# Attention exponentials in column halves, a third counts buffer in layer 0, and the last node network reordered by groups

**Trace summary.** The page is one execution under the profiler, slowest core; times in us unless marked ns, Lnnn a source line. Parts: engine busy times, 40 slices in busy tenths (PEclk is TensorE's granted clock), DMA queues, the critical chain, the costliest instruction groups (busy, mean ns, idle before and its releaser), DMA issues. The chain is left out here.

```text
span 3991.6 us, 69676 instructions
## 1 busy us (share of the span) xinstructions
PE 3291.9 (82%) x19240; PEld 2300.4 (58%) x19240; DVE 2851.5 (71%) x6145; ACT 1744.7 (44%) x3207; POOL 2368.8 (59%) x1789
## 2 busy tenths in 40 slices
PE   2899989886677886799996999969999677777764
PEld 1555555555344554577774777747777345555542
DVE  8677777745565775789896889968887456666634
ACT  1777777763454554443343343434333112222223
POOL 2677777777888883155554555545556317777730
PEclk9899999988778888899998999989999789999997
DMA  9633333343798997599996999969999415555550
GB/s 383 215 73 81 73 76 77 77 66 54 170 203 181 217 220 182 152 229 230 235 202 137 233 230 230 204 156 224 232 224 193 102 48 164 158 157 158 158 72 32
DMA packets 1185741, 649.33 MB, mean 163 GB/s; under 512 B 965298, under 2 KB 1143644, under 8 KB 1181980
## 3 DMA queue, kind: packets, MB, share of 16 engines
q1 hardware_dynamic: 1020748, 516.64, 52.7%
q0 software_dynamic: 164816, 130.66, 19.6%
HBM read 371.18 MB, written 112.08 MB: 121 GB/s over the span
## 5 line engine op out<-in xcount | busy, mean ns | idle before, releaser
L1268 POOL DMA_INDIRECT sums<-l_total,l_place x450 | 735.8, 1635 | 651.8 <-issue 373.8
L1101 PE MATMUL ps<-Thi 128*128 128x400 f16 x1600 | 566.0, 354 | 256.6 <-DVE l_L L1309 217.9
L1125 PE MATMUL ps<-Hhi,l_PThi 128*128 128x256 f16 x2500 | 682.2, 273 | 0.9 <-DMA l_PTlo<-l_elo 0.8
L1125 PE MATMUL ps<-Hlo,l_PThi 128*128 128x256 f16 x2500 | 682.2, 273 | 0.0
L1125 PE MATMUL ps<-Hhi,l_PTlo 128*128 128x256 f16 x2500 | 682.1, 273 | 0.0
L535 PE MATMUL ps<-prod,oh 128*128 128x512 f32 x880 | 514.4, 669 | 69.9 <-ACT prod L480 54.4
L299 POOL DMA_INDIRECT counts<-times,cell x280 | 508.0, 1814 | 103.8 <-issue 89.5
L1101 PE MATMUL ps<-Tlo,Thi 128*128 128x400 f16 x1600 | 565.3, 353 | 0.0
L1101 PE MATMUL ps<-Thi,Tlo 128*128 128x400 f16 x1600 | 562.2, 351 | 0.0
L417 POOL DMA_INDIRECT rows<-in_x_blocks,rec x440 | 424.2, 964 | 229.1 <-issue 125.7
L1828 POOL DMA_INDIRECT h_rows<-rows,h_sd x440 | 417.5, 949 | 176.0 <-issue 126.3
(11 more groups left out here) (242 smaller groups left out, 5816.9 us busy)
## 6 DMA issues: line engine op xcount, KB each, us to landing
l_L<-counts SPq DMA_DIRECT2D x100, 1600.0 KB
counts<-zeros SPq DMA_DIRECT2D x25, 1600.0 KB
counts<-l_L SPq DMA_DIRECT2D x25, 1600.0 KB, 6.0
l_ids<-in_ids SPq DMA_DIRECT2D x75, 384.0 KB
h_attr<-in_attr SPq DMA_DIRECT2D x220, 128.0 KB
l_attr<-in_attr SPq DMA_DIRECT2D x75, 192.0 KB
sums<-l_total,l_place POOLq DMA_INDIRECT x450
rows<-in_x_blocks,rec POOLq DMA_INDIRECT x440
```

The costliest lines, as they stand in the source:

```text
L1101: last = nc.tensor.matmul(ps[:, c % 4, 0:SC], T[a][:, t, q], T[b][:, t, cols], start=(t, a, b) == (0, 0, 0), stop=(t, a) == (1, 1))
L1125: last = nc.tensor.matmul(ps[:, 6 + k, 0:D], PT[a][:, k, t, :], HS[b][:, t, :], start=(t, a, b) == (0, 0, 0), stop=(t, a) == (W - 1, 1))
L1268: pool.indirect_dma_start(out=self.io["sums"], out_offset=bass.IndirectOffsetOnAxis(ap=place[:, k, q:q + 1], axis=0), in_=total[:, k, q, : ...
```

**Old kernel.**

| what | value |
| --- | --- |
| time of the profiled execution | 3993.32 us |
| its span in the trace | 3991.6 us |
| busy share: TensorE / VectorE / ScalarE / GpSimd | 82% / 71% / 44% / 59% |
| first and last exponential of attention start at | 1030.5 us and 3069.1 us |
| exponential over a window (128x3200), x100 | mean 2965 ns |
| high half over a window, x100 | mean 2860 ns |
| low half, a quarter window, x400 | mean 993 ns; 107.0 us of idle before them, 106.6 us of it for the high half |
| count scatters of GpSimd (line 299), x280 | 508.0 us busy, mean 1814 ns; 103.8 us of idle before them |
| first load of `layer3_nodes` issued at | 3857.03 us |
| 1100 to 1600 us: ScalarE's logarithm waiting for the load of counts | 113.2 us, 20 times, longest 21.8 us |

**Task.**

```python
# second layer: four rounds (in the kernel: "layer 0" to "layer 3" of attention)
for i in range(4):
    h_norm = h * rsqrt(sum(h * h, -1) + EPS)
    logits = betas[i] * sum(h_norm[src] * h_norm[dst], -1)
    m = segment_max(logits, dst)
    ex = exp(logits - m[dst])
    alpha = ex / (segment_sum(ex, dst)[dst] + EPS)
    h = relu(segment_sum(alpha[:, None] * h[src], dst))
...
# fourth layer, after the sum of the edges' messages (agg)
h = (1.0 + eps) * x + agg
h = relu(h @ W1 + b1) @ W2 + b2
h = relu((h - mean(h, 0)) * rsqrt(var(h, 0) + 1e-5) * gamma + beta)
out = layernorm(x + h)
```

**Modification.** Three things change.

1. In every layer the exponential and its high half are computed for columns 0 to 1599 and then for 1600 to 3199. Each half has its own partial sum, which VectorE adds. The low half's quarters 0 and 1 wait for the first half alone. The wait for the transposes of window w-2 moves ahead of the exponential.
2. In layer 0, `L` has three buffers; the load of window w waits for the exponential of window w-3. The tiles for edge sums, which layer 0 does not use, are not allocated there.
3. `layer3_nodes` is unrolled. `eps` is loaded first and the weights have their own semaphore; `AGG` is updated in place; TensorE transposes group g+2 and computes the first product of g+1 ahead of the second of g; `hT` and `gT` have two buffers; batch statistics follow each group; the relu after the batch norm is done in place over four windows; residual, layer norm statistics and the normalisation (now on ScalarE) are pipelined in fives, and the output of each five is stored once normalised.

```diff
-            L = self.sb(ctx, n + "L", [P, 2, NPAD])
+            L = self.sb(ctx, n + "L", [P, 2 if layer else 3, NPAD])
...
+            den_of = self.sb(ctx, n + "den_of", [P, 2, 2])
...
+            def buf(w, k):
+
+                return k if layer else w % 3
+
+            def half(h):
+
+                return slice(h * NPAD // 2, (h + 1) * NPAD // 2)
...
-                    wait_pos(sp, exp_ready, w - 1)
+                    wait_pos(sp, exp_ready, 2 * (w - 1 if layer else w - 2))
...
-                    sp.dma_start(L[:, k, :], table[bass.ds(at(w), 1), :, :]
+                    sp.dma_start(L[:, buf(w, k), :], table[bass.ds(at(w), 1), :, :]
...
-                    sp.wait_ge(e_high, w + 1)
+                    sp.wait_ge(e_high, 2 * (w + 1))
...
-                    nc.scalar.activation(Ex[:], L[:, k, :], ACT.Exp, bias=neg[:, k:k + 1],
-                                         accum_out=den[:, k:k + 1]).then_inc(exp_ready, 1)
-
-                def high(w, k):
-                    act.wait_ge(exp_ready, w + 1)
                     wait_pos(act, turned_in, 32 * (w - 1))
-                    nc.scalar.copy(parts[0][:, k, :], Ex[:]).then_inc(e_high, 1)
+                    for h in range(2):
+                        nc.scalar.activation(Ex[:, half(h)], L[:, buf(w, k), half(h)], ACT.Exp, bias=neg[:, k:k + 1],
+                                             accum_out=den_of[:, k, h:h + 1]).then_inc(exp_ready, 1)
+                        act.wait_ge(exp_ready, 2 * w + h + 1)
+                        nc.scalar.copy(parts[0][:, k, half(h)], Ex[:, half(h)]).then_inc(e_high, 1)
...
                 def low(w, k, part):
+                    if part * 2 % LOWS == 0:
+                        dve.wait_ge(e_high, 2 * w + part * 2 // LOWS + 1)
...
+                    t.link(dve, nc.vector.tensor_tensor(den[:, k:k + 1], den_of[:, k, 0:1], den_of[:, k, 1:2], ALU.add))
...
+                for g, (w, m) in enumerate(GROUPS):
+                    nc.vector.scalar_tensor_tensor(AGG[:, w:w + m, :], self.X[:, w:w + m, :], eps[:],
+                                                   AGG[:, w:w + m, :], ALU.mult, ALU.add).then_inc(h_ready, 1)
...
+                for c, (lo, m) in enumerate(CH):
+                    dve.wait_ge(r2, 2 * c + 2)
+                    for h in range(2):
+                        last = nc.vector.bn_stats(bst[:, h, c, :], Z[:, h, lo:lo + m])
...
+                for w in range(W):
+                    residual(w)
+                    if w:
+                        statistics(w - 1)
+                    if w and w % 5 == 0:
+                        variances(w // 5 - 1)
+                    if w >= 7 and w % 5 == 2:
+                        shifts(w // 5 - 1)
...
+                turns(0)
+                turns(1)
+                pe.wait_ge(weights_in, 96)
+                first(0)
+                for g in range(len(GROUPS)):
+                    if g + 2 <= last_group:
+                        turns(g + 2)
+                    if g + 1 <= last_group:
+                        first(g + 1)
+                    second(g)
...
+                for g in range(3):
+                    rectify(g)
+                for g in range(fives):
+                    root(g)
+                    if g + 3 <= last_group:
+                        rectify(g + 3)
+                    apply(g)
```

More of the change, by code:

```diff
@@ L905, in attention @@
         with ExitStack() as ctx:
-            L = self.sb(ctx, n + "L", [P, 2, NPAD])
+            L = self.sb(ctx, n + "L", [P, 2 if layer else 3, NPAD])
             floor, warm = self.sb(ctx, n + "floor", [P, 1]), self.sb(ctx, n + "warm", [P, 1])
             square_out = self.sb(ctx, n + "square_out", [P, 2, D])
[L909 to L915, removed]
+            if layer:
+                attr = self.sb(ctx, n + "attr", [P, 2, TABLES, MUL + 1])
+                ids = self.sb(ctx, n + "ids", [P, 2, TABLES * P], I32)
+                same = self.sb(ctx, n + "same", [P, 2, TABLES, P])
+                first = self.sb(ctx, n + "first", [P, TABLES, P])
+                total = self.sb(ctx, n + "total", [P, 2, TABLES, MUL + 1])
+                earlier, skip, spot = (self.sb(ctx, n + x, [P, 2, TABLES]) for x in ("earlier", "skip", "spot"))
+                place = self.sb(ctx, n + "place", [P, 2, TABLES], I32)
             Ex = self.sb(ctx, n + "E", [P, NPAD])
@@ L1134, in window_part @@
                     mix(w, k, turns)
-                pe.wait_ge(consts, 2)
+                pe.wait_ge(consts, 2 if layer else 1)
                 if layer == 0:
@@ L1249, in _ @@
                 nc.gpsimd.memset(floor[:], FLOOR).then_inc(consts, 1)
-                nc.gpsimd.memset(attr[:, :, :, MUL:MUL + 1], 1.0).then_inc(consts, 1)
+                if layer:
+                    nc.gpsimd.memset(attr[:, :, :, MUL:MUL + 1], 1.0).then_inc(consts, 1)
                 if layer == 0:
@@ L1308, in logit @@
                         dve.wait_ge(scored, NSC * w + c + 1)
-                        nc.vector.scalar_tensor_tensor(L[:, k, cols], ps[:, c % 4, 0:SC], betas[:, layer:layer + 1],
-                                                       L[:, k, cols], ALU.mult, ALU.add).then_inc(logits, 1)
+                        row = L[:, buf(w, k), cols]
+                        nc.vector.scalar_tensor_tensor(row, ps[:, c % 4, 0:SC], betas[:, layer:layer + 1], row,
+                                                       ALU.mult, ALU.add).then_inc(logits, 1)
                         if c < LOWS and before:
@@ L1315, in logit @@
                     dve.wait_ge(logits, NSC * (w + 1))
-                    t = Tally(chain, 0 if isinstance(w, int) and w == 0 else w * 3 - 2)
-                    t.link(dve, nc.vector.tensor_reduce(mx[:, k:k + 1], L[:, k, :], AX.X, ALU.max))
+                    t = Tally(chain, 0 if isinstance(w, int) and w == 0 else w * 4 - 3)
+                    t.link(dve, nc.vector.tensor_reduce(mx[:, k:k + 1], L[:, buf(w, k), :], AX.X, ALU.max))
                     nc.vector.tensor_scalar(neg[:, k:k + 1], mx[:, k:k + 1], -1.0, None,
@@ L1365, in invert @@
                 def invert(w, k):
-                    t = Tally(chain, w * 3 + (1 if isinstance(w, int) and w == W - 1 else 2))
+                    t = Tally(chain, w * 4 + (1 if isinstance(w, int) and w == W - 1 else 2))
                     wait_pos(dve, done, w - 1)
+                    t.link(dve, nc.vector.tensor_tensor(den[:, k:k + 1], den_of[:, k, 0:1], den_of[:, k, 1:2], ALU.add))
                     t.link(dve, nc.vector.reciprocal(rden[:, k:k + 1], den[:, k:k + 1]))
@@ L1920, in layer3_nodes @@
         nc, io, ps = self.nc, self.io, self.ps
-        loaded, eps1, h_ready, turned, moved = (self.sem("i_" + x) for x in ("loaded", "eps1", "h", "turned", "moved"))
+        first_in, weights_in = self.sem("i_first"), self.sem("i_weights")
+        eps1, h_ready, turned, moved = (self.sem("i_" + x) for x in ("eps1", "h", "turned", "moved"))
         z1, r1, z2, r2 = (self.sem("i_" + x) for x in ("z1", "r1", "z2", "r2"))
-        chain, bvar, bstd, coef, act_done, back, resid = (self.sem("i_" + x) for x in (
-            "chain", "bvar", "bstd", "coef", "act", "back", "resid"))
-        stored, bn_eps = self.sem("i_stored"), self.sem("i_bneps")
+        chain, bstats, bvar, bstd, coef = (self.sem("i_" + x) for x in ("chain", "bstats", "bvar", "bstd", "coef"))
+        rectified, back, resid, stats, var_ready, std_ready, shifted, written = (self.sem("i_" + x) for x in (
+            "rect", "back", "resid", "stats", "var", "std", "shifted", "written"))
+        inv_ready, stored, consts = self.sem("i_inv"), self.sem("i_stored"), self.sem("i_consts")
         CH = [(c, min(512, N - c)) for c in range(0, N, 512)]
+        last_group = len(GROUPS) - 1
+        fives = W // 5
         with ExitStack() as ctx:
@@ L1931, in layer3_nodes @@
             eps = sb("i_eps", [P, 1])
[L1932 to L1936, removed]
+            epsc = sb("i_epsc", [P, 1])
+            hT = sb("hT", [P, 2, 2, 512])
+            gT = sb("gT", [P, 2, 2, 512])
             Z = sb("Zi", [P, 2, NPAD])
@@ L1941, in layer3_nodes @@
             mul, shf = sb("i_mul", [P, 2]), sb("i_shf", [P, 2])
-            Y = sb("Yi", [P, W, D])
-            scalar_part, vector_begin, vector_part, written = self.norm_end(ctx, "last", Y)
+            st, mv, std, off = sb("i_st", [P, W, 6]), sb("i_mv", [P, W, 2]), sb("i_std", [P, W]), sb("i_off", [P, W])
             block = ctx.enter_context(nc.Block())
[L1946 to L1950, removed]
             @block.sync
             def _(sp):
+                sp.dma_start(eps[:], io["eps"].to_broadcast([P, 1])).then_inc(first_in, 16)
                 for name, tile in (("V1", V1), ("V2", V2)):
-                    sp.dma_start(tile[:], io[name].rearrange("(t p) n -> p t n", p=P)).then_inc(loaded, 16)
+                    sp.dma_start(tile[:], io[name].rearrange("(t p) n -> p t n", p=P)).then_inc(weights_in, 16)
```

(166 more changed lines are left out.)

19 lines of the change are left out of this document (5 added, 14 removed).

**Forecast.** It took layers 1 to 3 as TensorE-bound, layer 0 as a one-window loop limited by DMA traffic and scatters, the last node network as one chain; 35 + 37 + 3 = 75 us gained, so 3914 us, range 3888 to 3942.

**Outcome.** About level: a run takes 0.39% less time than it did.

The changed kernel takes 3970.95 us (median of 8 runs, 3960.87 to 3975.96) against 3986.94 us before (8 runs, 3977.87 to 3989.94): ratio 0.9961, 95% interval 0.9948 to 0.9975, so 16 us were gained and not 75. The profiled execution took 3963.99 us, its span is 3962.2 us.

The account below looks back on a forecast made before the run.

Parts of the forecast that it names:

- Halving the exponential there shortens only waits that TensorE does not feel: Layers 1 to 3 of attention: bound by TensorE at 16.7 us a window, so halving gives 3 us in all.
- the extra work of the halves: Layers 1 to 3, follow-up rival: halving costs only added work, about 0.5 us a window on ScalarE, 0.2 on VectorE; no chance given.
- a window's pace set by a loop through exponential, load into the freed buffer, logarithm, mask, maximum: Layer 0: this loop explains 25 us a window; without the load, 14.2; VectorE's own work would then allow 17 to 19.
- The 25 us from which the forecast started: Layer 0: window time before the change, read from the profile; set against 14.2 us it made the load worth about 10.8.
- a limit of 22 us a window by DMA traffic: Layer 0: DMA share is 0.97 at 25 us; at the 1.09 of layers 1 to 3 the same traffic needs 22.
- the scatters, worth 35 us after them: Layer 0: windows need GpSimd's scatters, ending near 1530 us, last load starting near 1570; gain about 35 us, not 24 x 6.
- The last node network, 37 us: `layer3_nodes`: 134 us as one chain; overlapped products, hidden batch statistics, earlier start and merged passes together save 37 us.
- the earlier start: `layer3_nodes`: starting earlier gives 3 us.
- products and what ran under them: `layer3_nodes`: groups start 10.0 us apart with 7.4 of products; run ahead, about 8, giving 12 us over six groups.
- the statistics up to the coefficients: `layer3_nodes`: batch statistics of 7.45 us go under the products, less the last, giving 6 us.
- the passes behind them: `layer3_nodes`: residual, statistics and normalisation, three passes, become one bounded by VectorE's 25 x 0.9 us, giving 16 us.
- The strongest way to slower (4001 us): Layer 0: load of w+3, waiting for scatters, blocks w+1's transposes in SyncE's order; 2 us a window, 50 in all; slower 0.03.

**Why the prediction was wrong.**

The forecast was 75 us: 35 from layer 0, 37 from the last node network, 3 from layers 1 to 3. The kernel gained 16. **The main cause is the order of the halves: in layers 1 to 3 the cast of the first half stands between the two halves of the exponential, which delays the next load of counts, and behind it the edge ids, until VectorE waits for them. That cost about 33 us; with both exponentials ahead of both casts, and nothing else changed, the kernel took 3937.89 us instead of 3970.95.**

- **Layers 1 to 3, "Halving the exponential there shortens only waits that TensorE does not feel", worth 3 us: wrong, and the step that failed.** They got 33 us longer. TensorE did set the pace before: 48 products 0.169 us apart, 75 products 0.109 us apart and 1.3 us for the edge sums make 17.6 us, and windows took 17.6 (not 16.7, which was counted from whole exponentials in 150 us). But VectorE was only 0.6 us a window ahead of it (6.1 us of waiting for TensorE's products over ten windows), and the prediction followed the halves forward, to the casts and low halves, and not to what waits for the exponential's end. SyncE's load of the next counts does. It moved from 3.46 to 5.30 us after the exponential's start; the transposes behind it were issued 0.43 us later and took 1.17 us longer; the ids behind those came 1.6 us later; VectorE's pause before using them grew from 0.73 to 1.80 us, TensorE's 48 score products, which wait for VectorE, from 7.95 to 8.63 us, and the window from 17.6 to 18.3 us. That the order is the cause is shown by the kernel with both exponentials ahead of both casts; that it acts through the load, the transposes and the ids is read from these starts.
- **The transposes** are slower behind a load that was issued shortly before. The Trainium skill, page "DMA: Bandwidth & Descriptors", section "Issuing engines are not separate DMA queues", says that all transfers end on the same 16 engines and interleave there, whoever issues them; the traces agree in part: in layers 1 to 3 the transposes took 7.66 us with the load issued 1.3 us ahead of them and 6.49 us with it 2.7 us ahead, but with exponential and cast in one piece again and the load 2.6 us ahead they took 7.07. Layer 0 of the changed kernel shows it over a wider range: 3.8 us in the median where the load was issued more than 7 us ahead, 5.9 to 6.2 us at 2.4 to 2.7 us, and 7.6 to 9.3 us at 0.6 to 0.9 us.
- **That the extra work of the halves was the cost** was the rival, and it fell: with the other order all of that work stays, and the kernel is as fast as with exponential and cast of layers 1 to 3 in one piece again (3937.89 and 3940.38 us).
- **Layer 0, a window's pace set by a loop through exponential, load into the freed buffer, logarithm, mask, maximum: right.** With the load taken out of the loop by the third buffer the windows between stops went from 22 to 19.5 us, near the 17 to 19 forecast. The 25 us from which the forecast started were a mean with stops in it, so the load was worth some 8 us of the loop by its own sum (22 less 14.2) and not 10.8. Halves with two buffers made these windows longer, 24.1 us.
- **Layer 0, a limit of 22 us a window by DMA traffic: wrong.** The windows between stops took 19.5 us, and with the scatters issued earlier nearly all windows did, at 253 GB/s.
- **Layer 0, the scatters, worth 35 us after them: right as a limit, wrong as a size.** The prediction compared only the end of the scatters with the last load and found 40 us of slack. But each window waits for its own edges, and the loads were already stopped for them along the way: 122.5 us of SyncE's waiting before, 130.0 after. Both kernels had the last of these stops, and the changed one left it only 4 us earlier (1512.49 against 1516.63 us); windows made shorter ahead of such a stop wait longer in it. So layer 0 gained 15.5 us by the two traces, but the old code of the layer took 633.9 us in one execution and 624.7 in another, and the new code 618.4, 628.8 and 617.3 in three: some 8 us in the mean, and not the 35 forecast. The third buffer taken away alone cost 12 us. With 16 more rounds of scatters issued ahead of attention the same buffer was worth 100 us (4098.54 against 4198.58 us); that kernel as a whole was 128 us slower than the changed one, since its attention began 234 us later.
- **The last node network, 37 us: right**, 40.0 by the traces and 44 when it was changed alone (3943.47 us). The change to attention, taken alone, thus lost 27 us: 33 lost in layers 1 to 3, some 6 gained in layer 0. By parts, from the trace: the earlier start gave 0.2 us and not 3, since the transposes of two groups now stand ahead of the first product (it starts 9.6 us after the first load, 9.8 before); products and what ran under them 13.9 us and not 12; the statistics up to the coefficients 7.1 and not 6; the passes behind them 18.8 and not 16.
- **The strongest way to slower (4001 us)** put the loss in layer 0, where a load waiting for scatters blocks the transposes behind it in SyncE's order. That blocking is there (at 1512 us the transposes start 0.64 us after the load that was held), but it was there before too.

Not settled: with either mending, one piece or the other order, layers 1 to 3 still take 7 to 13 us more, first exponential to last of each layer added up (1284.1 and 1281.3 us), than with attention unchanged (1274.8 us, and 1271.4 in the run with the node network alone). The waits for the ids stay at 1.1 to 1.2 us each there, though the load is issued nearly as early as before. Both mendings keep the wait for the transposes where the change put it, ahead of the exponential; nothing was run on that.

**What to carry to other kernels.**

Before splitting an instruction in pieces that alternate with others, look up every engine that waits for its last piece, and above all the queue that reloads its input: finishing all reads of a buffer first may be worth more than the early hand-over of a half. Where several things stand in one issuing engine's order, a delay of the first is passed on to all, and shows up in the wait of an operation that has nothing to do with it. A buffer more is worth only the time until the next wait that it does not remove, so price it between the stops and count the stops.

**What the runs showed of the hardware that was not expected.**

One exponential over 3200 columns takes 2.96 us with 0.19 us for its sum, two over 1600 columns 1.63 us and 0.19 us each; back to back they start 1.63 us apart, alternating with casts 3.18 us apart. Up to the end of the second cast the alternation takes 6.45 us and the other order 6.18; what it moves is the end of the second exponential.

With the scatters issued ahead of attention, TensorE's granted clock was 1.00, its upper level, over 300 us of layer 0 at 19.5 us a window. It was 0.86, 215 us at the upper level and 85 us at the lower, over the same stretch with two buffers and windows of 24 us, where TensorE's products waited for VectorE's logits for up to 4.8 us at a time (up to 2.1 us in the faster run).

A transpose of 128 x 3200 fp16 took longer the closer behind a 1.6 MB load it was issued. In layer 0 of the changed kernel, one window between stops and one behind a stop:

```profile
1328.60 0.39 SPq L1014 DMA_DIRECT2D l_L<-counts  x1
1336.03 3.85 SPq L1050 DMA_TRANSPOSE l_PThi<-l_ehi  x1
```

```profile
1512.49 0.39 SPq L1014 DMA_DIRECT2D l_L<-counts  x1
1513.13 7.62 SPq L1050 DMA_TRANSPOSE l_PThi<-l_ehi  x1
```

In every trace SyncE's next DMA was issued only after such a record had ended (at the least 0.1 us after), so a slower transpose delays whatever stands behind it in that engine's order.
